# Forward transform: high parts mostly on GpSimd, copies of y on ScalarE

### Which function is being tuned?

```python
x = x + conv3(conv2(conv1(gn(x))))        # per-sample 3x3 convolutions, weights mixed from 4 experts
# second layer, on v = gn(x):
X  = fft2(v).real - fft2(v).imag          # dht2d
Xr = flip_periodic(X)
Xc, Xrc = centre 64 x 64 modes of X and Xr
total = einsum('bixy,ioxy->boxy', (Xc + Xrc) / 2, weight) \
      + einsum('bixy,ioxy->boxy', (Xc - Xrc) / 2, flip_periodic(weight))
x = x + dht2d(pad(total)) / (256 * 256) + bias
```

### Which lines change?

GpSimd makes both halves of the high part of each odd group and the second half of each even group, in a loop of its own that runs ahead as loads and buffers allow. ScalarE makes the first half of the even groups and takes over the copies of `y`, ahead of the copies of the `f` before. VectorE makes only the low parts. The semaphore `hi_ready` becomes `hi_act` and `hi_pool`.

```diff
--- before.py
+++ after.py
@@ -909,8 +909,8 @@
             sem(n) for n in ("here", "pch", "dch", "pw", "sp_ready", "now_ready", "prep", "norm_ready", "rs_ready"))
         x_here = [sem(f"x_here{i}") for i in range(NX)]
 
-        hi_ready, lo_ready, y_ps, y_ready, f_ps, f_ready = (
-            sem(n) for n in ("hi_ready", "lo_ready", "y_ps", "y_ready", "f_ps", "f_ready"))
+        hi_act, hi_pool, lo_ready, y_ps, y_ready, f_ps, f_ready, passed = (
+            sem(n) for n in ("hi_act", "hi_pool", "lo_ready", "y_ps", "y_ready", "f_ps", "f_ready", "passed"))
         f_out = [sem(f"f_out{i}") for i in range(2)]
         mid_ps, mid_ready, mid_out, w_here = (
             sem(n) for n in ("mid_ps", "mid_ready", "mid_out", "w_here"))
@@ -1083,43 +1083,31 @@
                 nc.vector.tensor_copy(scale_now[even][:], norm[:, 0, bass.ds(s, 1), :].rearrange("p a c -> p (a c)")).then_inc(now_ready, 1)
                 dve.wait_ge(now_ready, s + 1)
 
-            def lo(g, j, n, even):
-
-                dve.wait_ge(hi_ready, n * 2 + (j + 1))
+            def lo(g, j, s, even):
+
+                if g % 2 or j:
+                    dve.wait_ge(hi_pool, s * 12 + (g // 2 * 3 + g % 2 + j + (g % 2 and 1)))
+                else:
+                    dve.wait_ge(hi_act, s * 4 + (g // 2 + 1))
                 part = lambda t: t[:, 2 * j:2 * j + 2, :].rearrange("p c w -> p (c w)")
                 ch = 4 * g + 2 * j
                 nc.vector.scalar_tensor_tensor(part(xl[g % NX]), part(xt[g % NX]), scale_now[even][:, ch:ch + 1], part(xh[g % NX]),
                                                ALU.mult, ALU.subtract).then_inc(lo_ready, 1)
 
-            def take_y(g, n, s):
-
-                buf = g % 2
-                dve.wait_ge(y_ps, n + 1 + NX)
-                dve.wait_ge(f_ps, n + 1)
-                if g == 0:
-                    dve.wait_ge(mid_ps, s + 1)
-                made = b1[buf][:, :, 0:4 * NH].rearrange("p x (c k) -> p x c k", c=4)
-                nc.vector.tensor_copy(y_mid[:, :, 4 * g:4 * g + 4], made[:, :, :, NH - 1])
-                for wc in range(2):
-                    last = nc.vector.tensor_copy(y[buf][:, wc], made[:, wc, :, 0:M].rearrange("p c (t k) -> p t c k", t=2))
-                last.then_inc(y_ready, 1)
-
             def sample(s, even, last):
                 snap = (lambda v: v) if isinstance(s, int) else dve.snap
-                n0 = snap(s * 8)
                 for g in range(8):
                     if g == 2 and not last:
                         take_scale(snap(s + 1), 1 - even)
                     if g < 6 or not last:
                         for j in range(2):
-                            lo((g + 2) % 8, j, n0 + (g + 2), even if g < 6 else 1 - even)
-                    take_y(g, n0 + g, s)
+                            lo((g + 2) % 8, j, s if g < 6 else snap(s + 1), even if g < 6 else 1 - even)
 
             dve.wait_ge(norm_ready, 1)
             take_scale(0, 0)
             for g in range(2):
                 for j in range(2):
-                    lo(g, j, g, 0)
+                    lo(g, j, 0, 0)
             with dve.Fori(0, S // 2 - 1) as pair:
                 for even in range(2):
                     sample(dve.snap(pair * 2 + even), even, False)
@@ -1131,17 +1119,57 @@
             pool.wait_ge(prep, 2)
             nc.gpsimd.tensor_tensor(gm[:, 1], dev[:], expo[:], ALU.pow).then_inc(pch, 1)
             nc.gpsimd.tensor_tensor(root[:], raw[:], expo[:], ALU.pow).then_inc(pch, 1)
+
+            def hi(g, n, use, even):
+
+                pool.wait_ge(x_here[g % NX], use * 16)
+                pool.wait_ge(y_ps, n + 1)
+                pool.sem_inc(passed, 1)
+                for j in range(1 - g % 2, 2):
+                    part = lambda t: t[:, 2 * j:2 * j + 2, :].rearrange("p c w -> p (c w)")
+                    ch = 4 * g + 2 * j
+                    nc.gpsimd.tensor_scalar(part(xh[g % NX]), part(xt[g % NX]), scale_now[even][:, ch:ch + 1], 0.0, ALU.mult, ALU.add
+                                            ).then_inc(hi_pool, 1)
+
+            def sample(s, even, last):
+                snap = (lambda v: v) if isinstance(s, int) else pool.snap
+                n0 = snap(s * 8)
+                for g in range(5 if last else 8):
+                    if g == 5:
+                        pool.wait_ge(now_ready, s + 2)
+                    hi((g + 3) % 8, n0 + (g + 3), s * 2 + ((g + 3) // 4 + 1), even if g < 5 else 1 - even)
+
+            pool.wait_ge(now_ready, 1)
+            for g in range(3):
+                hi(g, g, 1, 0)
+            with pool.Fori(0, S // 2 - 1) as pair:
+                for even in range(2):
+                    sample(pool.snap(pair * 2 + even), even, False)
+            sample(S - 2, 0, False)
+            sample(S - 1, 1, True)
+
         @block.scalar
         def _(act):
             def hi(g, n, use, even):
 
                 act.wait_ge(x_here[g % NX], use * 16)
                 act.wait_ge(y_ps, n + 1)
-                for j in range(2):
-                    part = lambda t: t[:, 2 * j:2 * j + 2, :].rearrange("p c w -> p (c w)")
-                    ch = 4 * g + 2 * j
-                    nc.scalar.activation(part(xh[g % NX]), part(xt[g % NX]), ACT.Copy, scale=scale_now[even][:, ch:ch + 1]
-                                         ).then_inc(hi_ready, 1)
+                part = lambda t: t[:, 0:2, :].rearrange("p c w -> p (c w)")
+                nc.scalar.activation(part(xh[g % NX]), part(xt[g % NX]), ACT.Copy, scale=scale_now[even][:, 4 * g:4 * g + 1]
+                                     ).then_inc(hi_act, 1)
+
+            def take_y(g, n, s):
+
+                buf = g % 2
+                act.wait_ge(y_ps, n + 1 + NX)
+                act.wait_ge(f_ps, n + 1)
+                if g == 0:
+                    act.wait_ge(mid_ps, s + 1)
+                made = b1[buf][:, :, 0:4 * NH].rearrange("p x (c k) -> p x c k", c=4)
+                nc.scalar.copy(y_mid[:, :, 4 * g:4 * g + 4], made[:, :, :, NH - 1])
+                for wc in range(2):
+                    last = nc.scalar.copy(y[buf][:, wc], made[:, wc, :, 0:M].rearrange("p c (t k) -> p t c k", t=2))
+                last.then_inc(y_ready, 1)
 
             def take_f(g, n, q, e):
 
@@ -1166,8 +1194,10 @@
                 for g in range(9):
                     if g == 5 and not last:
                         act.wait_ge(now_ready, s + 2)
-                    if g < 5 or g < 8 and not last:
+                    if g % 2 and (g < 5 or g < 8 and not last):
                         hi((g + 3) % 8, n0 + (g + 3), s * 2 + ((g + 3) // 4 + 1), even if g < 5 else 1 - even)
+                    if g < 8:
+                        take_y(g, n0 + g, s)
                     if g:
                         take_f(g - 1, n0 + (g - 1), q, e)
                 act.wait_ge(mid_ps, s + 2)
@@ -1180,7 +1210,7 @@
 
             act.wait_ge(norm_ready, 1)
             act.wait_ge(now_ready, 1)
-            for g in range(3):
+            for g in (0, 2):
                 hi(g, g, 1, 0)
             with act.Fori(0, S // NS - 1) as q:
                 for e in range(NS):
```

### What did one profiled run look like?

How to read it: one execution, slowest core, us unless ns; L and a number is a source line. 1 busy time by engine, 2 the same in 40 slices (tenths; PEclk the granted TensorE clock), 3 DMA queues, 4 the chain that set the end, 5 groups by cost and what they waited for, 6 DMA issues and landing times. The chain is left out here.

```text
span 4658.3 us, 121171 instructions
## 1 busy us (share of the span) xinstructions
PE 4319.9 (93%) x40114; PEld 2689.2 (58%) x40114; DVE 2766.9 (59%) x4426; ACT 3312.9 (71%) x6225; POOL 1800.2 (39%) x2099
## 2 busy tenths in 40 slices
PE   4999999999999999999999999999678877999998
PEld 2545554454545555554454545445477777888887
DVE  4555555555555555555555555555589975565555
ACT  3878888787878878788787888778578876333333
POOL 4465564555555555554545556455300000000000
PEclk9999999999999999999999999999899999999999
DMA  5877777786778777777786777778799978999999
GB/s 143 199 175 180 186 195 174 174 197 170 184 182 193 178 179 185 184 188 181 176 199 167 187 186 189 172 174 196 242 367 342 340 277 347 390 404 400 394 401 381
DMA packets 676835, 1092.21 MB, mean 234 GB/s; under 512 B 117520, under 2 KB 548400, under 8 KB 616560
## 3 DMA queue, kind: packets, MB, share of 16 engines
q1 hardware_dynamic: 675952, 1090.82, 81.4%
q10 hardware_dynamic: 768, 0.26, 0.0%
HBM read 763.44 MB, written 327.43 MB: 234 GB/s over the span
## 5 line engine op out<-in xcount | busy, mean ns | idle before, releaser
L370 PE MATMUL bank<-ring_B,w_now 128*64 128x512 f16 (+1 forms) x14283 | 3112.1, 379 | 93.2 <-DVE w_now L580 47.0
L370 PE MATMUL bank<-ring_A,w_now 128*64 128x512 f16 (+1 forms) x14283 | 3112.2, 379 | 0.0
L370 PEld LDWEIGHTS bank<-ring_B,w_now 128*64 128x64 f16 x14283 | 1557.3, 110 | 1531.8 <-issue 55.9
L370 PEld LDWEIGHTS bank<-ring_A,w_now 128*64 128x64 f16 x14283 | 1558.5, 110 | 41.3
L593 DVE SCALAR_TENSOR_TENSOR ring_A<-bank,ring_A 128x512 f16<-128x512 f32 (+1 forms) x1027 | 697.7, 679 | 1193.3 <-ACT ring_A L438 1160.9
L308 ACT COPY ring_B<-ring_A 64x516 f32<-64x516 f32 x1590 | 988.2, 621 | 533.8 <-DVE ring_A L593 421.6
L310 ACT COPY ring_B<-ring_A 64x516 f32<-64x516 f32 x1059 | 658.5, 622 | 12.3
L438 ACT ACTIVATE ring_A<-bank 128x512 f16<-128x512 f32 (+1 forms) x1027 | 600.6, 585 | 48.3 <-PE bank L370 30.4
L743 POOL TENSOR_TENSOR ring_A<-xn,ring_A 128x512 f16<-128x512 f32 x515 | 581.5, 1129 | 94.6 <-POOL xn L741 93.8
L1414 PE MATMUL i_ob<-i_back,i_u 128*128 128x256 f32 x2048 | 530.3, 381 | 13.8 <-ACT i_u L1440 11.0
L1469 DVE SCALAR_TENSOR_TENSOR i_ot<-i_ob,i_bias_bc,i_xt 128x512 f32<-128x512 f32 x512 | 362.8, 747 | 299.4 <-DMA i_xt<-x 204.3
(11 more groups left out here) (160 smaller groups left out, 4470.7 us busy)
## 6 DMA issues: line engine op xcount, KB each, us to landing
f_xt<-x SPq DMA_DIRECT2D x128, 1024.0 KB, 7.3
i_xt<-x SPq DMA_DIRECT2D x128, 1024.0 KB, 16.5
out<-i_ot SPq DMA_DIRECT2D x128, 1024.0 KB, 14.1
st_in_A<-in_x SPq DMA_DIRECT2D x65, 1024.0 KB, 7.4
st_in_B<-in_x SPq DMA_DIRECT2D x65, 1024.0 KB, 7.7
x_in_A<-in_x SPq DMA_DIRECT2D x324, 192.0 KB, 3.9
res_A<-in_x SPq DMA_DIRECT2D x324, 192.0 KB, 5.1
res_B<-in_x SPq DMA_DIRECT2D x324, 192.0 KB, 5.0
```

Source lines behind the costliest of these rows:

```text
L370: last = nc.tensor.matmul(dst[64 * half:64 * half + 64, 0:nb * IMG], w_now[n][:, w, 64 * dx:64 * dx + 64], r[side][:, kind, s0:s0 + nb, dx ...
```

### How fast was the old version?

| | us |
|---|---|
| median of 3 runs | 4654.69 (4652.49 to 4656.88) |
| span of the profiled execution (its own time) | 4658.3 |
| busy PE / PEld | 4319.9 / 2689.2 |
| busy DVE / ACT / POOL | 2766.9 / 3312.9 / 1800.2 |
| forward transform: first high part to the last low part | about 3337 to 3787 |
| a load of 1 MB, issue to landing, median | 7.3 |

### What happened to the run time?

The kernel now needs 0.69% more time.

| | before | changed |
|---|---|---|
| median, us | 4653.59 (4647.7 to 4656.88) | 4681.99 (4676.83 to 4693.61) |
| ratio, 95% interval | | 1.0069 (1.0052 to 1.0086) |
| span of the profiled execution | 4658.3 | 4679.2 |
| first to last start of a low part | 3338.7 to 3785.1: 446 us | 3339.6 to 3823.7: 484 us |
| busy DVE / ACT / POOL | 2766.9 / 3312.9 / 1800.2 | 2819.5 / 3199.6 / 2158.8 |

The kernel became 28 us slower, with the whole 95% interval above 1. The forward transform grew by 38 us; in the profiled execution the inverse transform, from the first `i_ob` matmul to the last, took 675 us against 687 before, which gives some back. Nothing was changed there.

A forecast was written before the change was run, and what follows sets the result against it. With engines at 2.3 to 2.8 us a group, loads were to bound the forward transform: 160 MB at 385 GB/s, 415 us against some 450. That saves 35 us, giving 4620 us, range 4598 to 4645.

The forecast's parts named there:

- VectorE's share: Forward transform: without the y copies VectorE falls from 3.13 us to about 2.4 us a group.
- GpSimd's price: Forward transform: a 1024-column high part takes 1.5 us, scaled from 0.772 us for 512 columns; 2.3 us a group.
- The strongest way to the other side: Forward transform: GpSimd's operations take 2.5 us beside VectorE, 3.7 us a group, ending at 4680 us; slower had chance 0.06.
- ScalarE's sum: Forward transform: half a high part (0.57 us), copies of y and three of f together stay under 2.8 us a group.
- The loads as the next limit: Forward transform: every engine could run faster, so loads decide; 160 MB at 385 GB/s takes 415 us, 35 us less.

### Why was the prediction wrong?

The prediction was 4620 us, 35 us faster, with a range of 4598 to 4645. The measured time was 4682 us, 28 us slower, ratio 1.0069 (1.0052 to 1.0086).

**The main cause: VectorE's low part and GpSimd's high part take turns.** The low part reads the input and the high part, both in SBUF; the GpSimd operation that makes a high part also reads SBUF. Where the two meet, the low part is recorded with 2.13 us instead of 1.28 and GpSimd's operation with 2.08 instead of 1.12. The 256 low parts kept VectorE busy for 453 us instead of 316. That is 137 us more, and the copies of `y`, at 0.7 us for each of 128 groups, had given back only some 90. With one input of the low part in PSUM and nothing else changed, the low parts took 1.28 us again (all 256 of them lay between 1273 and 1283 ns) and the kernel 4622 us, beside 4648 for the kernel before. With GpSimd filling the same tiles without reading it took 4624 us. With GpSimd reading another SBUF tile nothing improved: 4689 us. The Trainium skill says so in SBUF — State Buffer, section Who interferes with whom: a VectorE instruction with two SBUF inputs contends with a GpSimd instruction that reads SBUF, and not with one that only writes. By that rule the first two variants should lose the contention and the third keep it; all three runs agree.

**The step that failed: VectorE's share, "What is left there is about 2.4 us a group".** From it the prediction concluded that every engine could run a group in 2.3 to 2.8 us and that the loads would decide, with 415 us for the stage. It took VectorE's 1.28 us for a low part from a kernel in whose forward transform GpSimd did nothing, and carried it over to one in which GpSimd works beside it. The group costs VectorE 2 x 1.20 us plus 0.86 us for each of 1.5 GpSimd operations that meet a low part, 3.69 us; the stage took 484 us for 128 groups, 3.8 us each, against 3.5 before. A second, smaller gap showed with GpSimd making two of four halves: VectorE's sum is 3.26 us there and the loads' 3.3, yet the stage took 3.5 us a group. The prediction took the slowest of the paces alone as the time, and here the waits for loads came on top of VectorE's work; no run isolated why.

**GpSimd's price.** It was scaled to 1.5 us from an operation of the convolutions with 0.77 us for 512 columns. Undisturbed the operation takes 1.12 us; in the changed kernel its mean was 1.87 in the middle of the stage. The operation of the convolutions takes scale and offset from a tile, this one the scale alone; no run shows whether that is the difference. The even 0.77 us of the convolutions could also be read as a sign that the two engines don't disturb each other. But VectorE's frequent operations there, such as the ones that make `ring_A` and the outputs, read PSUM and one SBUF tile, and that is the case which runs undisturbed here too.

**The strongest way to the other side** was named: GpSimd's operations, slowed to 2.5 us beside VectorE because both read the same buffers, ending at 4680 us. The time came out within 2 us of it, and the two engines do slow each other, but the number is luck. GpSimd was not the pace: in 400 us of the stage it waited 100 us for loads, while VectorE was 98% busy in a stretch of 100 us. Nor was it the same buffers: with GpSimd reading another tile the kernel took 4689 us. Anything slower had 6% as its chance, and the prediction gave no row for so low a figure.

**ScalarE's sum held.** With its remaining high part, the copies of `y` and those of `f` it was put under 2.8 us a group; it was busy for 54 of 100 us, about 2.1 us a group. The larger copies of `y` took 0.39 us each there.

**The loads as the next limit** were right as a mechanism, once the turns were gone: with the PSUM input the DMA engines were 98 to 101% busy. The sizes were somewhat high: the prediction put 160 MB at 385 GB/s, 415 us; in the trace of that variant the stage moved 154 MB at 361 GB/s in 426 us. The variant is 26 us below the kernel before by the medians and 32 us by the ratio of 0.9932, where the prediction had 35.

**Both halves of the change apart.** With GpSimd making three of four high parts and the copies of `y` left on VectorE the kernel took 4713 us. So the move to GpSimd costs 65 us against the 4648 beside it, and moving the copies brings back some 31 (62 and 30 us by the ratios). With GpSimd making two of four halves and ScalarE two, it took 4659 us, no different from before (ratio 1.0012, 0.9996 to 1.0028), and the forward transform 450 us against 446.

What stays open: the forward transform grew by 38 us and the kernel by 28. In the profiled execution the inverse transform, which the change doesn't touch, was 12 us shorter, 675 against 687 us. In the profiles of the variants it took 676 to 685 us, whatever the forward transform did, and no run isolated what moves it.

### What carries over to other kernels?

Before work goes to GpSimd, look at what VectorE reads in the same stage: an operation with two SBUF inputs takes turns with a GpSimd operation that reads SBUF (here 0.86 us for each 128x1024 one that meets it, and 0.7 us on average over the 192 of the stage), so a move meant to unload VectorE can load it. A duration that was measured while the neighbour engine was idle, or did another kind of work, need not hold beside it. If the move is wanted, keep one input of VectorE's operation in PSUM, or give GpSimd work that only writes. Even then the loads left only 26 to 32 us to win here. As the Trainium skill has it in Perfetto Trace Analysis, section Optimizing Scalar/DVE Operations, moving operations between these two engines might not help.

### What did the runs show of the hardware?

The hold is shorter than the recorded duration: alone the two operations are recorded with 1.28 and 1.12 us, 2.40 in sum, yet in turns the pair takes 2.06 us. A single meeting in the changed kernel shows the same:

```profile
3378.56 1.12 POOL L1131 TENSOR_SCALAR f_xh<-f_xt,f_scale_now 128x1024 f16<-128x1024 f32 x1 [2.71 <-DMA f_xt<-x]
3379.50 1.28 DVE L1094 SCALAR_TENSOR_TENSOR f_xl<-f_xt,f_scale_now,f_xh 128x1024 f16<-128x1024 f32 x1 [1.38 <-ACT f_xh L1158]
```

The low part started 0.94 us into the GpSimd operation, 0.18 us before its recorded end, and wasn't held up. The Trainium skill, SBUF — State Buffer, section Terms, speaks of an exclusive lock that is held for the full instruction. The alternation agrees with an exclusive lock; the 2.06 us and this meeting show a hold that ends before the record does.

VectorE's small copy of the scales, SBUF to SBUF, was drawn in as well. Least, median and greatest ns, in the kernel before, with one input of the low part in PSUM, and with GpSimd only writing:

```profile
L1083 DVE COPY f_scale_now<-f_norm x16: 166/170/180, 3337.2 to 3747.4; 128x32 f32 x14, 128x32 f32<-128x32 f32 x2
```

```profile
L1083 DVE COPY f_scale_now<-f_norm x16: 173/175/1059, 3342.7 to 3730.3; 128x32 f32 x14, 128x32 f32<-128x32 f32 x2
```

```profile
L1083 DVE COPY f_scale_now<-f_norm x16: 172/178/1006, 3344.8 to 3730.7; 128x32 f32 x14, 128x32 f32<-128x32 f32 x2
```

The median stays, but single copies of 128x32 took 1.0 us, with GpSimd only writing too. One of them, with the GpSimd operation beside it:

```profile
3469.57 0.95 POOL L1131 MEMSET f_xh<- 128x1024 f16 x1 [1.51 <-DMA f_xt<-x]
3469.59 0.96 DVE L1083 COPY f_scale_now<-f_norm 128x32 f32 x1
```

In these two variants 13 copies took over 0.3 us, and each of them ended 0.03 us after the end of the GpSimd operation that ran beside it. So an SBUF copy can be held up by a GpSimd operation that only writes, where the low part was not. This is read from the times; no run took GpSimd's operation away from such a copy alone.
